# Graph network on one core: edge records that carry the destination's x and a_dst, and attention as one scan a chunk

### What is the reference?

```python
# layer 0: attention; segments are the edges of one src
hp = einsum('nf,hfo->hno', h, w)                      # 4 heads
a_src, a_dst = einsum('hnf,f->hn', hp, w_src), einsum('hnf,f->hn', hp, w_dst)
e = leaky_relu(a_src[:, src] + a_dst[:, dst] + fc_b[0], 0.2)
e = exp(e - segment_max(e.T, src).T[:, src])
att = e / segment_sum(e.T, src).T[:, src]
out = mean_heads(segment_sum(att[:, :, None] * hp[:, dst, :], src)) + bias
# layer 2: the weights summed over the edges of one dst
aggr = segment_sum(x[target] * W[:, None], target)    # target = dst
```

### What was edited?

A record grows from 4 to 40 words: the destination's x (32) and a_dst (4) ride in it. The rows of the nodes are scattered to the first edge of each dst in a zeroed array `xs` (during `stage_count`), and `stage_rank` spreads them along the edges of a dst by a segmented scan on VectorE, with ScalarE turning the layout before (`turn`) and after (`fill`). The 98 scatters of `asrc_rows` move to the start of `stage_rank`; a fifth word marks the first edge of a src. In `stage_rank` four one-hots are made by one instruction, with operands in PSUM. The order of the two counts is swapped. In `stage_attend` the gather is gone, SyncE loads records, and all heads and values of a chunk go through one scan, with a column of starting values ahead of each row; ScalarE makes the decays and copies the sums to the layout of the store. A new `stage_weights` sums the edge weights by a scan, and the one-hots and products for them leave `stage_spline`. A stage of gathers for unsorted `dst` (`stage_unsorted_rows`) is passed over for these inputs; some released semaphores are cleared after the second count; x is loaded again in `stage_attend_nodes`, since its tile is lent to `stage_attend`.

```diff
-REC = 4
 DLW = 3
 T0W = F + H
+REC = 4 + T0W
+KEPT = 3
+ATW = H + 1
...
-            for i in range(H):
-                sp.dma_start(m.asrc_at.rearrange("(p j) h -> p (j h)", p=P)[:, i * J:(i + 1) * J], zeros[:, :]).then_inc(s_out, 16)
+            for i in range(T0W):
+                sp.dma_start(m.xs.rearrange("(p j) w -> p (j w)", p=P)[:, i * J:(i + 1) * J], zeros[:, :]).then_inc(m.s_zeroed, 16)
+            for i in range(ATW):
+                sp.dma_start(m.asrc_at.rearrange("(p j) h -> p (j h)", p=P)[:, i * J:(i + 1) * J], zeros[:, :]).then_inc(m.s_zeroed, 16)
...
-        if k == 1:
+        if k == 0:
             s_sc = sem("s_sc")
 
             @block.gpsimd
             def _(pool):
+                pool.wait_ge(m.s_zeroed, 16 * (T0W + ATW))
                 for b in range(B):
-                    pool.indirect_dma_start(out=m.asrc_at, out_offset=bass.IndirectOffsetOnAxis(ap=m.i_start[:, b:b + 1], axis=0),
-                                            in_=m.asrc_rows[:, b * H:(b + 1) * H], in_offset=None,
+                    pool.indirect_dma_start(out=m.xs, out_offset=bass.IndirectOffsetOnAxis(ap=m.i_start[1][:, b:b + 1], axis=0),
+                                            in_=m.t0_rows[:, b * T0W:(b + 1) * T0W], in_offset=None,
                                             bounds_check=EP - 1, oob_is_err=False).then_inc(s_sc, 16)
...
+                        sp.wait_ge(s_rawfree, it * 2 + (h + 1))
+                        sp.sem_inc(m.step_sp, 1)
+                        for c, (k, col) in enumerate(columns(chains)):
+                            sp.dma_start(raw[:, c * T * T0W:(c + 1) * T * T0W],
+                                         xs[:, bass.ds((it * 2 + h) * (T * T0W) + col * T0W, T * T0W)]).then_inc(s_raw, 16)
...
+                        pool.wait_ge(s_filled, it * 2 + (h + 2))
...
             prime(pool, m, s_sent)
+            for b in range(B):
+                pool.indirect_dma_start(out=m.asrc_at, out_offset=bass.IndirectOffsetOnAxis(ap=m.i_start[0][:, b:b + 1], axis=0),
+                                        in_=m.asrc_rows[:, b * ATW:(b + 1) * ATW], in_offset=None,
+                                        bounds_check=EP - 1, oob_is_err=False).then_inc(s_sc, 16)
             either(pool, ranked)
...
 
-                s = t % R
+                s = t // G % 2
                 for c, (k, col) in enumerate(chains):
-                    dve.wait_ge(s_upd[c], n + (t + 1))
-                    dve.tensor_scalar(oa[c][:, s, :], m.lane_b[:, :], m.lo[k][:, bass.ds(n + (t + col), 1)], None, ALU.is_equal)
-                    dve.tensor_scalar(ob[c][:, s, :], m.lane_b[:, 0:B], m.hi[k][:, bass.ds(n + (t + col), 1)], None, ALU.is_equal).then_inc(s_hot[c], 1)
+                    dve.wait_ge(s_upd[c], n + t)
+                    dve.sem_inc(m.step_dve, 1)
+                    dve.tensor_tensor(oa[c][:, s, :, :], bcast(ps_lane, 1, G), bcast(m.lo_b[k][:, bass.ds(n + (t + col), G)], 2, P), ALU.is_equal)
+                    dve.tensor_tensor(ob[c][:, s, :, :], bcast(ps_lane[:, 0:B], 1, G), bcast(m.hi[k][:, bass.ds(n + (t + col), G)], 2, B),
+                                      ALU.is_equal).then_inc(s_hot[c], 1)
...
                 dve.sem_inc(m.step_dve, 1)
                 for c in CHAINS:
-                    dve.tensor_scalar(oat[h][c][:, :], lrow[h][c][:, :], m.part[:, 0:1], None, ALU.is_equal).then_inc(s_lane[c], 1)
+                    dve.tensor_tensor(oat[h][c][:, :], lrow[h][c][:, :], ps_part.broadcast_to([P, T * P]), ALU.is_equal).then_inc(s_lane[c], 1)
+
+            def spread(chains, it, h):
+
+                cells = len(columns(chains)) * T0W * S
+                dve.wait_ge(s_turned, it * 2 + (h + 1))
+                dve.wait_ge(s_filled, it * 2 + (h + 1))
+                dve.sem_inc(m.step_dve, 1)
+                width = GROUP * S
+                for g in range(cells // width):
+                    c, cut = g // (T0W // GROUP), slice(g * width, (g + 1) * width)
+                    dve.tensor_tensor_scan(xout[:, cut], keep[:, c * width:(c + 1) * width], xin[:, cut], 0.0, ALU.mult, ALU.add)
+                dve.drain()
+                dve.tensor_copy(xin[:, 0:cells:S], xout[:, T:cells:S])
...
+            def turn(chains, it, h):
+
+                lots = len(columns(chains))
+                act.wait_ge(s_raw, it * (32 * lots) + 16 * lots * (h + 1))
+                act.wait_ge(s_spread, it * 2 + (h + 1))
+                act.sem_inc(m.step_act, 1)
+                for c in range(lots):
+                    last = act.activation(turned(xin)[:, c, :, 1:S],
+                                          raw[:, c * T * T0W:(c + 1) * T * T0W].rearrange("p (t f) -> p f t", f=T0W), ACT.Copy)
+                last.then_inc(s_rawfree, 1)
+                for c in range(lots):
+                    column = (same[:, c, bass.ds((it * 2 + h) * T, T)] if lots == 2 else m.same[:, bass.ds((it * 2 + h) * T, T)])
+                    last = act.activation(turned(keep)[:, c, :, 1:S], bcast(column, 1, GROUP), ACT.Copy)
+                last.then_inc(s_turned, 1)
+
+            def fill(chains, it, h):
+
+                act.wait_ge(s_spread, it * 2 + (h + 2))
+                act.wait_ge(s_sent[h], it * (16 * 2 * T) + 16)
+                act.sem_inc(m.step_act, 1)
+                rv = recs[h][:, :].rearrange("p (t w) -> p t w", w=REC)
+                for c in range(len(columns(chains))):
+                    last = act.activation(rv[:, c * T:(c + 1) * T, 4:REC], turned(xout)[:, c, :, 1:S].rearrange("p f t -> p t f"), ACT.Copy)
+                last.then_inc(s_filled, 1)
...
+def stage_weights(nc, m):
...
+            dve.tensor_tensor(same[:, 1:J], list3[:, 1:J, 1], list3[:, 0:J - 1, 1], ALU.is_equal)
+            dve.tensor_tensor(same[:, 0:1], list3[:, 0, 1:2], prev[:, :], ALU.is_equal)
+            dve.drain()
+            dve.tensor_reduce(m.whole[1][:, :], same[:, :], AX, ALU.min)
+            dve.tensor_tensor_scan(run[:, :], same[:, :], list3[:, :, 2], 0.0, ALU.mult, ALU.add)
+            dve.drain().then_inc(s_ready, 1)
+            dve.wait_ge(s_turned, 1)
+            dve.tensor_copy(tr[:, :, :], ps[0:1, 0:2 * P].rearrange("p (a q) -> p a q", q=P))
+            dve.drain()
+            dve.tensor_tensor_scan(shifted[:, 1:P], tr[:, 1, 0:P - 1], tr[:, 0, 0:P - 1], 0.0, ALU.mult, ALU.add)
+            dve.drain().then_inc(s_ready, 1)
+            dve.wait_ge(s_turned, 2)
+            dve.tensor_copy(begin[:, :], ps[:, 2 * P:2 * P + 1])
+            dve.drain()
+            dve.tensor_tensor_scan(run[:, :], same[:, :], list3[:, :, 2], begin[:, 0:1], ALU.mult, ALU.add)
+            dve.drain().then_inc(s_ready, 1)
...
+            def put(n, it, h):
+                sp.wait_ge(s_done, n + 3)
+                sp.sem_inc(m.step_sp, 1)
+                sp.dma_start(out[:, bass.ds(n * (C * S0W), C * S0W)], sc[h][:, :]).then_inc(s_put[h], 16)
...
-                    sp.wait_ge(s_done, it * 2 + (h + 1))
+                    n = it * 2 + h
+                    sp.wait_ge(s_used, n + 1)
+                    sp.wait_ge(s_kept, n + 1)
                     sp.sem_inc(m.step_sp, 1)
-                    sp.dma_start(out[:, bass.ds((it * 2 + h) * (C * S0W), C * S0W)], sc[h][:, :]).then_inc(s_put[h], 16)
+                    sp.dma_start(rec[h][:, :], records[:, bass.ds((n + 2) * (C * REC), C * REC)]).then_inc(s_rec[h], 16)
+                    put(n, it, h)
...
-            with pool.Fori(0, TURNS) as it:
-                for h in range(2):
-                    pool.wait_ge(s_ask, it * 2 + (h + 1))
-                    pool.sem_inc(m.step_pool, 1)
-                    for c in range(C):
-                        pool.indirect_dma_start(out=got[h][:, c * T0W:(c + 1) * T0W], out_offset=None, in_=m.t0,
-                                                in_offset=bass.IndirectOffsetOnAxis(ap=ask[h][:, c:c + 1], axis=0)).then_inc(s_got[h], 16)
+            for b in range(B):
+                pool.indirect_dma_start(out=m.sumw[:, b:b + 1], out_offset=None, in_=m.sw,
+                                        in_offset=bass.IndirectOffsetOnAxis(ap=m.i_end[1][:, b:b + 1], axis=0)).then_inc(s_w, 16)
+            pool.wait_ge(s_w, 16 * B)
...
+            def logits(n, h):
+
+                rv, a3 = words(rec[h]), asrc[:, bass.ds(n * (C * ATW), C * ATW)].rearrange("p (c w) -> p c w", w=ATW)
+                ev, mv, qv = heads(e[h], W), heads(mx[h], W), heads(penf[h], W)
+                dve.tensor_tensor(ev[:, :, 1:W], rv[:, :, 4 + F:REC].rearrange("p c h -> p h c"), a3[:, :, 0:H].rearrange("p c h -> p h c"), ALU.add)
+                dve.drain()
+                dve.scalar_tensor_tensor(ev[:, :, 1:W], ev[:, :, 1:W], 0.2, ev[:, :, 1:W], ALU.mult, ALU.max)
+                dve.drain()
+                dve.tensor_tensor_scan(mx[h][:, :], penf[h][:, :], e[h][:, :], 0.0, ALU.add, ALU.max)
+                dve.drain()
+                dve.tensor_copy(heads(e[1 - h], W)[:, :, 0], mv[:, :, C])
```

(160 more changed lines are left out.)

370 lines of the change are left out of this document (204 added, 166 removed).

### What did one profiled run look like?

One profiled execution on the slowest core, in us unless ns is written; L12 is line 12 of the kernel. 1 busy time (PEld: TensorE's weight loads), 2 busy tenths in 40 slices (PEclk: granted clock), 3 DMA queues, 4 the chain that ended last, 5 costly groups with the idle time before them and its releaser, 6 DMA issues. The chain is left out here.

```text
span 9906.2 us, 93905 instructions
## 1 busy us (share of the span) xinstructions
PE 3144.7 (32%) x16406; PEld 2887.4 (29%) x16406; DVE 5716.5 (58%) x23463; ACT 858.2 (9%) x3028; POOL 6885.5 (70%) x7057
## 2 busy tenths in 40 slices
PE   4578777777600000000044334443342000000003
PEld 3477777777600000000032333333332000000002
DVE  8787777777647777777745767777674000001103
ACT  5522111111100000000021000000000000000000
POOL 0557777777767777777634777777775777777775
PEclk8755555555555555555556555555555555555555
DMA  1211111111112222222214333333331111111111
GB/s 55 9 61 53 53 53 48 49 53 53 45 55 76 70 69 69 69 74 72 80 29 139 92 93 91 91 91 91 93 89 40 26 26 26 26 26 26 28 28 34
DMA packets 382479, 583.10 MB, mean 59 GB/s; under 512 B 209705, under 2 KB 295818, under 8 KB 371242
## 3 DMA queue, kind: packets, MB, share of 16 engines
q0 software_dynamic: 252256, 235.61, 10.7%
q1 hardware_dynamic: 129994, 345.48, 10.3%
HBM read 367.98 MB, written 212.62 MB: 59 GB/s over the span
## 5 line engine op out<-in xcount | busy, mean ns | idle before, releaser
L1225 POOL DMA_INDIRECT got<-t_dram,ask x1664 | 1601.6, 962 | 714.8 <-issue 506.6
L627 POOL DMA_INDIRECT rec_dram<-recs,place x1664 | 1676.3, 1007 | 555.4 <-issue 506.7
L1489 POOL DMA_INDIRECT got<-x3t_dram,ask x1664 | 1571.6, 944 | 555.0 <-issue 506.8
L791 POOL DMA_INDIRECT got<-t_dram,ask x1664 | 1581.8, 951 | 510.2 <-issue 505.3
L716 PE MATMUL ps_fetch<-next_sb,lane_onehot_t 128*128 128x98 f32 x3328 | 1188.0, 459 | 434.2 <-DVE junk L654 422.2
L1515 DVE TENSOR_TENSOR_SCAN scanned<-ps_same_d,scanned,got 128x64 f32<-128x64 f32 x832 | 203.9, 326 | 1876.4 <-DMA got<-x3t_dram,ask 1876.4
L1313 PE MATMUL ps_w<-w_block,w_lane 128*128 128x98 f32 x3328 | 831.4, 432 | 1317.9 <-DVE w_block L1282 1300.4
L853 DVE TENSOR_TENSOR_SCAN scanned<-exps,scanned,p_times_x 128x32 f32<-128x32 f32 x6656 | 1189.6, 262 | 0.0
L1313 PEld LDWEIGHTS ps_w<-w_block,w_lane 128*128 128x128 f32 x3328 | 741.2, 328 | 1408.1 <-issue 1408.1
L718 PE MATMUL ps_next<-next_sb,ident 128*128 128x98 f32 x3328 | 1056.0, 421 | 0.0
L716 PEld LDWEIGHTS ps_fetch<-next_sb,lane_onehot_t 128*128 128x128 f32 x3328 | 914.1, 336 | 476.0 <-issue 453.4
(11 more groups left out here) (315 smaller groups left out, 5790.7 us busy)
## 6 DMA issues: line engine op xcount, KB each, us to landing
s_dram<-scanned SPq DMA_DIRECT2D x52, 2176.0 KB
krow<-keyrow_dram SPq DMA_DIRECT2D x106, 512.0 KB, 5.7
lrow<-lorow_dram SPq DMA_DIRECT2D x106, 512.0 KB, 6.8
got<-t_dram,ask POOLq DMA_INDIRECT x3328, 2.6
rec_dram<-recs,place POOLq DMA_INDIRECT x1664
s_dram<-scanned SPq DMA_DIRECT2D x52, 512.0 KB
got<-x3t_dram,ask POOLq DMA_INDIRECT x1664, 2.3
s_dram<-scanned SPq DMA_DIRECT2D x26, 1024.0 KB
```

Of the source, the lines that this page charges most:

```text
L627: pool.indirect_dma_start(out=m.rec, out_offset=bass.IndirectOffsetOnAxis(ap=place[h][:, t:t + 1], axis=0), in_=recs[h][:, t * REC:(t + 1) ...
L791: pool.indirect_dma_start(out=got[h][:, c * T0W:(c + 1) * T0W], out_offset=None, in_=m.t0, in_offset=bass.IndirectOffsetOnAxis(ap=ask[h][: ...
L1225: pool.indirect_dma_start(out=got[h][:, c * T1W:(c + 1) * T1W], out_offset=None, in_=corner_rows, in_offset=bass.IndirectOffsetOnAxis(ap=a ...
L1489: pool.indirect_dma_start(out=got[h][:, c * F:(c + 1) * F], out_offset=None, in_=m.x3t, in_offset=bass.IndirectOffsetOnAxis(ap=ask[h][:, c ...
```

### How long did it take before?

| | before |
|---|---|
| time, median of 3 | 9,908.37 us |
| profiled execution: its own time / its span | 9,908.01 / 9,906.2 us |
| GpSimd busy | 6,885.5 us (70%) |
| VectorE busy | 5,716.5 us (58%) |
| TensorE busy | 3,144.7 us (32%) |
| ScalarE busy | 858.2 us (9%) |
| mean granted TensorE clock | 0.521 |

### Did it help?

New time over old: 0.9203, so faster.

The kernel after takes 9,117.29 us, the median of 4 runs (9,115.86 to 9,121.89), beside 9,908.03 us before (9,907.34 to 9,909.49): a ratio of 0.9203, with a 95% interval of 0.9187 to 0.9218. The profiled execution has a span of 9,114.9 us, 791.3 us less than before, and a mean granted TensorE clock of 0.522 beside 0.521. It lies inside the range; the saving is 67 us smaller than the predicted 858 us.

What follows compares the result with a forecast made beforehand. It took GpSimd's indirect transfers to set the pace in rank and attend, VectorE in attend afterwards. Attend -970, zeroing +60, rank +25, weights +40, small work +22, spline -35 sum to -858 us: 9,050 us, 8 in 10 between 8,890 and 9,230.

Steps and rivals of the forecast that it cites:

- attend -970 us, at 21.5 us a chunk: Attend loop: gather gone, VectorE sets the pace; 52 chunks at 21.5 us, 1,120 us against 2,092, -970 us.
- wide scatters cost nothing: Rank stage: its 1,664 scatters, now landing 160 instead of 16 bytes, were still priced at 1.34 us each.
- the strongest rival: Rank stage: a scatter takes 2.0 us instead of 1.34, +1,100 us, kernel near 10,150 us; chance of slower 0.04.
- the rank term: Rank stage: 98 more scatters, 131 us, less a first lot of about 43 us, perhaps quicker transfers; +25 us net.
- Zeroing the wide table: Zeroing xs: 31 MB more, 123 us at 257 GB/s, about half hidden behind the loading; +60 us.
- The new stage that sums the edge weights: New weights stage: serial, +40 us.
- The spline stage: Spline stage: dropped one-hots lie off GpSimd's path; -35 us from a quicker transfer and a shorter last chunk.
- Skipping, clearing and reloading: Skipped stage, the clearing and the reload of x: +22 us together.

### Why was the prediction right in its main term, and where it missed?

**The main cause.** The attend loop, which walks the sorted records in 52 chunks, left GpSimd. Before, 32 gathers a chunk at 0.951 us and 0.30 us of issue made it 40.2 us a chunk, with VectorE waiting about 8 us in each. After, there is no gather, and one scan of 4,356 elements (9.23 us) in place of 132 short ones (23.4 us) lets VectorE finish a chunk in 21.34 us. The stage fell by 994 us, more than the whole 791 us; everything else together gave 203 us back. That neither half is enough was measured. With two of the four heads' scans and products left out of the kernel before, and the gather kept, the time fell by 15 us to 9,892.8 us, at 40.2 us a chunk. With 31 of 32 gathers left out and the old scans kept, it fell by 395 us to 9,513.4 us, at VectorE's 32.7 us a chunk. Only the gather gone and VectorE's loop rewritten around one long scan together brought 994 us.

**The step "attend -970 us, at 21.5 us a chunk" held** (-994 us at 21.34 us). The scan was put at 9.6 us from a 1,664-element scan of the kernel before and took 9.23 us, 2.12 ns an element. The products were put at 7.7 us at most and took 8.3 us, a bound that was too low; VectorE waited 0.5 to 1 us for a record as allowed. The stage also lost start and end time around the loop: 1,164.4 us in all, of which 51 chunks are 1,088 us.

**The step "wide scatters cost nothing" held, and the strongest rival fell.** The rival was that the rank stage, which gives each edge its place and sends its record to DRAM, would slow down to 2.0 us a scatter. A scatter of 160 bytes a record took 957 ns, less than the 1,007 ns of 16 bytes, so the kernel didn't end near 10,150 us. The prediction had let the transfer quicken where VectorE's operands moved to PSUM. The median is 958 ns in both kernels; what went away is a tail, of which the slowest, 2.4 to 2.5 us, lay under the pair of 2,048-element comparisons (2.48 us) of the kernel before. The slowest rank transfer fell from 2,467 to 977 ns, but several things changed at once there and no run changed that alone, so its cause isn't shown. The Trainium skill, "SBUF — State Buffer", section "Who interferes with whom", says that a VectorE instruction with two SBUF inputs contends with a GpSimd instruction that reads SBUF; the trace of the kernel after agrees in its attend loop, where a transfer issued during the 9.23 us scan took 9.18 us.

**The step that failed is the size of the rank term: "+25 us" measured +130 us.** It was worked out at GpSimd's pace: 98 scatters more, less the first lot of 43 us that runs meanwhile, and quicker transfers. (Its 1.34 us a transfer had the 48.7 us wait at the stage's start in it; with the issue gap alone it was 1.31 us, which moves the term by about 2 us.) At that pace the stage wouldn't have grown: where the loading, turning, spreading and filling of the riding words were left out, GpSimd never waited for VectorE and the stage took 2,219.5 us, beside 2,227.6 before and 2,357.9 after. What took the gain was the compute loop of VectorE, TensorE and ScalarE that makes the records, which became longer than GpSimd's. At 1.26 us a transfer GpSimd needs 40.3 us for a lot of 32, or 80.6 us for the two lots of a loop turn; the loop turn takes 88.3 us ((2,896.36 - 1,307.30) / 18). GpSimd stands for VectorE once a turn (timeline of GpSimd, kernel after, three turns one behind the other):

```profile
1572.35 0.96 POOL L731 DMA_INDIRECT rec_dram<-recs,place  x1 [7.55 <-DVEq L823]
...
1661.13 0.96 POOL L731 DMA_INDIRECT rec_dram<-recs,place  x1 [8.29 <-DVEq L823]
...
1748.67 0.96 POOL L731 DMA_INDIRECT rec_dram<-recs,place  x1 [7.04 <-DVEq L823]
```

The prediction priced the spread (VectorE's scans that carry a row along the edges of its node) and the fill (ScalarE's copies into the records) only as a possible delay of the scatter and never added them to the loop that makes the records.

Four runs show it. Without the 98 scatters (125 us of GpSimd's time) the kernel gained only 24 us, and GpSimd's wait for VectorE grew from 145 to 246 us. Without the load, the turn (ScalarE's copies ahead of the spread), the spread and the fill it gained 133 us and that wait was zero. Without the six spread scans alone it gained 74 us, without ScalarE's copies alone 53 us. Before, the same loop was shorter than GpSimd's 42.0 us a lot and its VectorE waited 369.7 us in all for scatters to land; after, 23.9 us. These are the rows of VectorE's waits, before and after (us in total, times, longest):

```profile
DVE place L684 <- DMA rec_dram<-recs,place: 369.7, 45, 10.9
...
DVE place L815 <- DMA rec_dram<-recs,place: 23.9, 1, 23.9
```

The reserve that the prediction took for granted was spent, and not by the riding words alone. In its first three turns, ahead of such waits, the loop before took 72 us a turn ((807.25 - 591.94) / 3), 12 us under GpSimd's 84. The loop after without the riding words took 81.2 us a turn over the 15 turns in which VectorE waited for no scatter ((2,694.59 - 1,476.21) / 15), about GpSimd's 80.6. So other changes in that loop had used the reserve up, and the 7 us a turn of the riding words stood open as soon as the lead was gone that the 98 scatters had given the compute loop, at about 1,300 us. The lines at both ends of these stretches (timeline of VectorE, the kernel before, then the one without the riding words):

```profile
591.94 0.17 DVE L684 TENSOR_TENSOR place<-base,rank 128x16 int32<-128x16 f32 x1 [0.70 <-issue]
...
807.25 0.17 DVE L684 TENSOR_TENSOR place<-base,rank 128x16 int32<-128x16 f32 x1 [0.71 <-issue]
...
1476.21 0.69 DVE L753 TENSOR_TENSOR lane_onehot<-ps_lane_below,lo_b 128x512 bf16<-128x512 f32 x1 [7.54 <-issue]
...
2694.59 0.69 DVE L753 TENSOR_TENSOR lane_onehot<-ps_lane_below,lo_b 128x512 bf16<-128x512 f32 x1 [7.63 <-issue]
```

Two more things in that loop changed, and no run took them alone, so what used up the first 9 us stays open. The one-hots, made four at a time, fell from 890 to 521 us of summed records. The 106 transposed one-hots, now compared with a column in PSUM instead of a scalar, rose from 1,290 to 2,286 ns each, 105 us in all. VectorE's busy time in the stage as a whole rose from 1,589 to 1,797 us; the records of single operations overlap, so their sums don't say what the loop takes.

**The small terms.** Zeroing the wide table was put at +60 us and the load stage grew by 62.1 us, by another route than worked out. The prediction took 257 GB/s, from a stretch in which the transfer engines were busy for only 0.69 of the time, and half of 123 us hidden. The trace shows 416 GB/s between 60 and 108 us, at which 31 MB take 75 us, but little of it hidden, because the 41 fills stand in the transfer queue ahead of the key rows that the counting needs; VectorE's wait at that barrier grew from 14.2 to 72.3 us (rows of VectorE's waits, before and after, below). The new stage that sums the edge weights took 27 us instead of 40. The spline stage, which gathers by destination, gave 19 us instead of 35, since its 1,664 gathers kept their pace (962 ns). Skipping, clearing and reloading came to about 3 us net instead of 22: +7.2 before rank, -1.8 and -2.4 behind attend. The sum of the misses is +105 in rank, -24 in attend, -13 in weights, +16 in spline, -19 in the small work, +2 in the load: +67 us, the difference between 858 and 791.

```profile
DVE zero_b L287 <- PEq L81: 14.2, 1, 14.2
...
DVE zero_b L311 <- PEq L93: 72.3, 1, 72.3
```

**What stays open.** Once in each loop turn of the rank stage VectorE stands still for 6.4 to 8.0 us with no semaphore that the trace shows, 25 times; it makes the second lot of a turn 47 to 48 us long against 40.6 to 40.8 us. The kernel before has such pauses too (99.3 us in all on its line of one-hots), and so has the kernel after without the riding words (184.9 us). The timeline below is of the kernel after, VectorE's last work ahead of the pause and its first behind it, with SyncE's transfers between.

```profile
2582.14 0.33 SPq L705 DMA_DIRECT2D krow<-keyrow_dram  x1
...
2582.57 0.38 SPq L705 DMA_DIRECT2D lrow<-lorow_dram  x1
...
2582.76 0.17 DVE L822 COPY recs<-attr 128x32 f32 x1
2583.14 0.33 SPq L705 DMA_DIRECT2D krow<-keyrow_dram  x1
2583.56 0.38 SPq L705 DMA_DIRECT2D lrow<-lorow_dram  x1
...
2590.87 0.69 DVE L759 TENSOR_TENSOR lane_onehot<-ps_lane_below,lo_b 128x512 bf16<-128x512 f32 x1 [7.93 <-issue]
```

In the pause the transfer engines carry 2 MB of broadcast loads, and one 8 KB packet of the instruction queue, which took 1.76 us. In other windows such packets took 0.3 to 2.1 us; one of 1.4 us, beside the next loads (2,630 to 2,640 us), met no pause of VectorE, so a slow packet doesn't by itself make one. The Trainium skill, "Runtime: NRT & Kernel Launch", section "Instruction fetch mechanics", says that a taken branch whose target lies outside the fetched window stalls until the target's page has been fetched. That would fit a pause at the loop's turn while the transfer engines are full; no run tested it, so the cause of the pause stays open.

### What carries over to other kernels?

Taking work off the engine that sets a loop's pace is worth the distance to the next engine's pace and no more: here leaving out the gather alone gave 395 us, leaving out half of the scans alone 15 us, and the gather gone with one long scan 994 us. Before adding work to an engine "off the path", add it to that engine's own time for one turn of the loop and compare it with the pace; here a margin of 12 us a turn of the rank loop was spent without being counted, and the quicker transfers bought nothing. A segmented scan of many short pieces is worth joining into one long one with a zero factor at each joint where VectorE sets the pace, and where GpSimd has no transfers beside it that matter (next section).

### What did the runs show of the hardware that was not expected?

- An indirect scatter of 128 records costs GpSimd the same for 16 and for 160 bytes a record: a median of 958 ns in both kernels (means 1,007 and 957 ns), with 0.30 us of issue between two.
- GpSimd's transfers stood still beside long VectorE operations. The 98 gathers of summed weights in the attend stage took 2,521 ns on average, but the length goes by what VectorE does meanwhile: 0.94 to 1.1 us beside its small operations, 1.7 to 2.6 us beside the four products, 9.18 us beside the long scan, each time until about 0.8 us after the scan's end. They cost nothing here, since the loop waits for none of them; that a gather left in this loop would be held up in the same way is likely and was not run. One round of it (timeline, kernel after):

```profile
3098.71 9.23 DVE L1113 TENSOR_TENSOR_SCAN run<-decays,p_times_x 128x4356 f32<-128x4356 f32 x1 [0.26 <-ACT scanned L1157]
3099.52 9.18 POOL L1050 DMA_INDIRECT sumw<-sw_dram,i_end  x1 [0.30 <-issue]
...
3109.01 1.04 POOL L1050 DMA_INDIRECT sumw<-sw_dram,i_end  x1 [0.30 <-issue]
...
3110.34 0.94 POOL L1050 DMA_INDIRECT sumw<-sw_dram,i_end  x1 [0.30 <-issue]
```

- Zeroing DRAM from a tile ran at 416 GB/s (60 to 108 us), against 257 GB/s in the table stage of the kernel before. The Trainium skill, "HBM Reference", section "Specifications (TRN2)", gives about 425 GB/s for a core that streams alone; the trace agrees.
- One-hots made four at a time, with the lanes in PSUM, took 688 + 558 ns for four of 128 and of 98 elements; one at a time they took 276 + 267 ns each. A 2,048-element comparison went the other way when its scalar operand became a broadcast PSUM column: 1,290 to 2,286 ns.
